# Attention's way out: last weights in the bias tile, last rows on VectorE, last projections in three banks, GpSimd's sums ahead of the gate fetches

## The edit

For the last pair alone (is_last) the spread weights are read into the bias tile, VectorE does the scaling of the old rows, the adds and the gain, and ScalarE copies the turned weights before two other copies. The last three projections go to banks 0, 4 and 3; that of the pair but two is done one turn earlier, in two parts, and the others no longer wait for the norm of the pair just before. 36 transposes without use are issued ahead of the last rows' transposes. The scratch of the hidden tiles' logits moves from the bias tile to spread_w. In the experts' part, sums of group 2 go ahead of the first gates' fetch and keep_ids, and sums of group 5 ahead of the second's.

```diff
@@ -379,6 +379,19 @@
             for e in range(DEPTH):
                 body(full + (DEPTH + e), lambda o: e + o < 0, lambda o: full + (DEPTH + 1 + min(0, e + o + 1)), True)
+        def is_last(edge, on, o):
+            return edge and on(o) and not on(o + 1)
+
+        def out_bank(edge, on, o):
+            if is_last(edge, on, o):
+                return bank[3]
+            if edge and on(o) and not on(o + 3):
+                return b_o if not on(o + 2) else bank[0]
+            return b_o
+
+        def weights_of(last):
+            return bias[:, :, :].rearrange("p (w g) q -> p w g q", w=2) if last else spread_w
+
         def done(eng, signal, n):
             eng.wait_ge(signal, n + 2)
@@ -417,16 +430,22 @@
                         sp.wait_ge(wo_done, 2)
                     sp.dma_start(wo_raw, io["wo"][:, half_wo(a), :]).then_inc(wo_in, 16)
-                def weights_in(n):
+                def weights_in(n, last):
+                    to = weights_of(last)
                     if isinstance(n, int) and n == 0:
                         sp.wait_ge(wo_done, 3)
                     sp.wait_ge(weight_out, n * 16 + 17)
                     alone(sp, passed)
-                    free(sp, o_ready[0], n)
-                    alone(sp, passed)
-                    free(sp, o_ready[1], n)
+                    if last:
+                        for c in range(NG):
+                            done(sp, biased[c], n)
+                            alone(sp, passed)
+                    else:
+                        free(sp, o_ready[0], n)
+                        alone(sp, passed)
+                        free(sp, o_ready[1], n)
                     for t in range(2):
-                        sp.dma_start(spread_w[t * DH:(t + 1) * DH, :, :, :].rearrange("p w g q -> p (w g q)"),
+                        sp.dma_start(to[t * DH:(t + 1) * DH, :, :, :].rearrange("p w g q -> p (w g q)"),
                                      keep["weight_dram"][t * 2 * KO:(t + 1) * 2 * KO, :]
                                      .rearrange("(o r) q -> o (r q)", o=1).to_broadcast([DH, 2 * KO * P]))\
                             .then_inc(weight_in, 16)
...
@@ -598,15 +617,15 @@
                         mask_bias(j - 3, 2)
                     if on(-3):
                         mask_bias(j - 3, 1)
-                    if on(-5):
+                    if on(-5) and not is_last(edge, on, -5):
                         scale_old(j - 5, 1)
                     if on(-7):
                         rms_root(j - 7)
-                    if on(-5):
+                    if on(-5) and not is_last(edge, on, -5):
                         add_new(j - 5, 0)
                     if on(-1):
                         key_root(j - 1)
-                    if on(-5):
+                    if on(-5) and not is_last(edge, on, -5):
                         add_new(j - 5, 1)
                     if edge and on(0) and j == 2:
                         pool.wait_ge(keep["consts_ready"], 1)
@@ -624,11 +643,11 @@
                         query_root(j)
                     if on(-3):
                         new_sums(j - 3, carry)
-                    if on(-6):
+                    if on(-6) and not is_last(edge, on, -6):
                         gain(j - 6)
                     if on(-3):
                         new_weight(j - 3)
-                    if on(-4):
+                    if on(-4) and not is_last(edge, on, -4):
                         scale_old(j - 4, 0)
                     if on(-2):
                         mask_bias(j - 2, 3)
...
@@ -761,11 +780,13 @@
                         key_parts(j - 2)
                     if on(-6):
                         square(j - 6)
+                    if is_last(edge, on, -3):
+                        weights(j - 3)
                     if on(-3):
                         probs_part(j - 3, 0)
                     if on(-3):
                         probs_part(j - 3, 2)
-                    if on(-3):
+                    if on(-3) and not is_last(edge, on, -3):
                         weights(j - 3)
                     if on(-3):
                         probs_part(j - 3, 1)
...
@@ -900,12 +921,27 @@
                     nc.vector.reciprocal(new[:, 1, :, :], total[:, 1, :].rearrange("p (g t) -> p g t", t=2))\
                         .then_inc(inv_ready, 1)
-                def scale_new(n, b):
+                def scale_new(n, b, last):
                     g = slice(b * 4, (b + 1) * 4)
+                    scaled = flat(weights_of(last)[:, 1, g, :])
                     dve.wait_ge(weight_in, n * 32 + 33)
                     done(dve, pv_ready[b], n)
-                    nc.vector.tensor_tensor(flat(spread_w[:, 1, g, :]), b_pv[b][:, :], flat(spread_w[:, 1, g, :]),
-                                            ALU.mult).then_inc(pv_scaled[b], 1)
+                    nc.vector.tensor_tensor(scaled, b_pv[b][:, :], scaled, ALU.mult).then_inc(pv_scaled[b], 1)
+
+                def last_rows(n, b, carry):
+                    g = slice(b * 4, (b + 1) * 4)
+                    to = weights_of(True)
+                    free(dve, o_ready[b], n)
+                    nc.vector.tensor_tensor(to[:, 0, g, :], state[:, bass.ds(carry, 1), g, :].rearrange("p o g t -> p (o g) t"),
+                                            to[:, 0, g, :], ALU.mult).then_inc(old_scaled[b], 1)
+                    done(dve, old_scaled[b], n)
+                    done(dve, pv_scaled[b], n)
+                    free(dve, oT_done[b], n)
+                    nc.vector.tensor_tensor(state[:, 1, g, :], to[:, 0, g, :], to[:, 1, g, :], ALU.add).then_inc(o_ready[b], 1)
+
+                def last_gain(n):
+                    done(dve, y_normed, n)
+                    nc.vector.tensor_tensor(y, y, keep["g_out"][:, :], ALU.mult).then_inc(y_ready, 1)
                 def out_parts(n, b):
                     g = slice(b * 4, (b + 1) * 4)
@@ -948,7 +984,7 @@
                 def logits_elsewhere(n):
                     done(dve, logits_kept, n)
-                    spare = bias[:, 0:NT * E // P, :].rearrange("p h j -> p (h j)").rearrange("p (t e) -> p t e", e=E)
+                    spare = spread_w[:, 0, :, :].rearrange("p g q -> p (g q)").rearrange("p (t e) -> p t e", e=E)
                     nc.vector.tensor_tensor(spare, keep["logits"][:, NONE, :].unsqueeze(1).to_broadcast([P, NT, E]),
                                             spread(keep["unseen"][:, :], [P, NT, E]), ALU.mult).then_inc(elsewhere, 1)
                     dve.wait_ge(elsewhere, 2)
...
@@ -970,13 +1008,17 @@
                     if on(-2):
                         query_parts(j - 2, 1)
                     if on(-4):
-                        scale_new(j - 4, 0)
+                        scale_new(j - 4, 0, is_last(edge, on, -4))
+                    if is_last(edge, on, -4):
+                        last_rows(j - 4, 0, carry)
                     if on(-3):
                         value_parts(j - 3)
                     if on(-3):
                         inverse(j - 3)
                     if on(-4):
-                        scale_new(j - 4, 1)
+                        scale_new(j - 4, 1, is_last(edge, on, -4))
+                    if is_last(edge, on, -4):
+                        last_rows(j - 4, 1, carry)
                     if on(0):
                         key_stats(j)
                         if edge and j == 0:
@@ -1022,6 +1064,8 @@
                             nc.vector.tensor_scalar(keep["null_bias"][:, :], keep["null_bias"][:, :], -1.0, None, ALU.mult)\
                                 .then_inc(keep["consts_ready"], 1)
                             dve.wait_ge(keep["consts_ready"], 1)
+                    if is_last(edge, on, -6):
+                        last_gain(j - 6)
                     if on(-6):
                         out_rows(j - 6)
                     if on(-1):
...
@@ -1105,15 +1149,16 @@
                     nc.tensor.transpose(b_w[0:4 * KO, 0:P], weight[:, :, :, :].rearrange("p t w g -> p (t w g)"),
                                         ident[:, :]).then_inc(weight_turned, 1)
-                def project(n):
+                def project(n, out, ks=range(KO)):
                     if isinstance(n, int) and n == 0:
                         pe.wait_ge(wo_done, 3)
                     done(pe, oT_done[0], n)
                     done(pe, oT_done[1], n)
-                    for k in range(KO):
-                        last = matmul3(nc, b_o[:, :], (oT_hi[:, k, :], oT_lo[:, k, :]),
+                    for k in ks:
+                        last = matmul3(nc, out[:, :], (oT_hi[:, k, :], oT_lo[:, k, :]),
                                        (keep["wo_hi"][:, k, :], keep["wo_lo"][:, k, :]), k == 0, k == KO - 1)
-                    last.then_inc(proj_ready, 1)
+                    if KO - 1 in ks:
+                        last.then_inc(proj_ready, 1)
                 def rows_turned(n):
```

(47 more changed lines are left out.)

## The program it belongs to

```python
def cond(x, attn_bias, mask, g_in, null_attn_bias, null_kv, Wq, Wkv, Wo, g_out):   # one key head
    b, n, _ = x.shape                                    # 16, 512 (512 features)
    xn = layernorm(x, g_in)
    q = (xn @ Wq).reshape(b, n, 16, 64).transpose(0, 2, 1, 3) * 64 ** -0.5
    kv = xn @ Wkv
    k = jnp.concatenate([nk, kv[..., :64]], axis=1)      # nk, nv: one row of null_kv in front
    v = jnp.concatenate([nv, kv[..., 64:]], axis=1)
    sim = jnp.einsum('bhid,bjd->bhij', q, k) + bias      # bias: null column, then 16x512x512
    sim = jnp.where(causal_mask, neg, sim)
    sim = jnp.where(mask_p[:, None, None, :], sim, neg)
    out = jnp.einsum('bhij,bjd->bhid', jax.nn.softmax(sim), v)
    out = out.transpose(0, 2, 1, 3).reshape(b, n, 1024) @ Wo
    return layernorm(out, g_out)

def ffn(x, norm_weight, router_weight, router_bias, fc1_weight, fc1_bias, fc2_weight, fc2_bias):
    xn = xf / jnp.sqrt(jnp.mean(xf * xf, -1, keepdims=True) + EPS) * norm_weight   # 8192 rows
    logits = xn @ router_weight.T + router_bias          # 16 experts
    probs = jax.nn.softmax(logits, axis=-1)
    _, idx = jax.lax.top_k(logits.T, 512)                # each expert takes its 512 best rows
    xe = xn[idx]
    h = jnp.einsum('ecd,efd->ecf', xe, fc1_weight) + fc1_bias[:, None, :]   # F = 2048
    y = jnp.einsum('ecf,edf->ecd', gelu(h), fc2_weight) + fc2_bias[:, None, :]
    gates = jnp.take_along_axis(probs.T, idx, axis=1)
    # rows weighted by gates, added up per row, divided by the sum of that row's gates

x = x + ffn(cond(x, ...))
```

## The kernel as it stood

| what | before |
|---|---|
| median of 3 runs | 2032.74 us (2030.89 to 2033.56) |
| the profiled execution | 2032.58 us, its span 2030.7 us |
| TensorE busy | 1909.7 us, 94% of the span |
| VectorE, ScalarE, GpSimd busy | 1528.7 us, 1320.7 us, 1224.9 us |
| mean granted clock | 0.982 |
| TensorE on the chain that ended last | 66% |

### One profiled run, no edit

How to read it: one execution, slowest core, us unless ns; L and a number is a source line. 1 busy time by engine, 2 the same in 40 slices (tenths; PEclk the granted TensorE clock), 3 DMA queues, 4 the chain that set the end, 5 groups by cost and what they waited for, 6 DMA issues and landing times.

```text
span 2030.7 us, 41958 instructions
## 1 busy us (share of the span) xinstructions
PE 1909.7 (94%) x12602; PEld 1698.6 (84%) x12602; DVE 1528.7 (75%) x2356; ACT 1320.7 (65%) x2624; POOL 1224.9 (60%) x1234
## 2 busy tenths in 40 slices
PE   3889999986779999999999999999999999999996
PEld 3778888875678899889989989898999889899995
DVE  5788988874876778777777877777787877777763
ACT  4667777752645766667666666766666676766663
POOL 2678877864045657475566747556674756667461
PEclk9999999997999999999999999999999999999998
DMA  6664444334833435252443525344352524435251
GB/s 256 232 195 139 126 126 137 104 80 136 276 84 110 113 122 140 93 151 88 145 114 119 150 83 150 92 141 114 119 150 83 150 89 144 106 127 141 93 130 32
DMA packets 90254, 263.12 MB, mean 130 GB/s; under 512 B 20593, under 2 KB 22353, under 8 KB 85073
## 3 DMA queue, kind: packets, MB, share of 16 engines
q1 hardware_dynamic: 70866, 211.44, 32.7%
q0 software_dynamic: 17024, 34.19, 8.9%
q10 hardware_dynamic: 2304, 16.78, 2.2%
HBM read 223.47 MB, written 55.60 MB: 137 GB/s over the span
## 4 chain that ended last, share of the span: by engine, by line
PE 66%; DVE 4%; ACT 2%; issue 2%; POOL 1%; DMA 0%; SPq 0%; DVEq 0%; ACTq 0%; POOLq 0%
PE experts_b_a L2237 17%; PE experts_b_y L252 11%; PE experts_b_y L253 11%; PE experts_b_y L254 11%; PE experts_b_b L2237 9%; PE experts_b_c L2237 4%; PE experts_b_turn L2217 1%; ACT experts_h L1747 1%; DVE experts_x_lo L1901 1%; PE experts_b_turn L2226 1%; PE experts_b_c L2226 1%; POOL experts_rows_meta L1556 0%; DVE experts_w_lo L1961 0%; POOL experts_rows L1569 0%; DVE experts_h_lo L1964 0%
## 5 line engine op out<-in xcount | busy, mean ns | idle before, releaser
L252 PE MATMUL experts_b_y<-experts_w_hi,experts_h_hi 128*128 128x512 f32 x1024 | 406.8, 397 | 0.0
L253 PE MATMUL experts_b_y<-experts_w_lo,experts_h_hi 128*128 128x512 f32 x1024 | 404.7, 395 | 0.0
L254 PE MATMUL experts_b_y<-experts_w_hi,experts_h_lo 128*128 128x512 f32 x1024 | 399.6, 390 | 0.0
L1531 POOL TENSOR_TENSOR experts_s_raw<-experts_w_raw 128x256 f32<-128x256 f32 x128 | 135.2, 1056 | 423.7 <-DMA experts_w_raw<-in_w 420.0
L2237 PE MATMUL experts_b_a<-experts_x_hi,experts_w_hi 128*128 (+1 forms) x1024 | 291.1, 284 | 12.2 <-ACT experts_u_copy L1715 6.2
L2237 PE MATMUL experts_b_a<-experts_x_hi,experts_w_lo 128*128 (+1 forms) x1024 | 290.6, 284 | 0.0
L2237 PE MATMUL experts_b_a<-experts_x_lo,experts_w_hi 128*128 (+1 forms) x1024 | 290.4, 284 | 0.0
L254 PEld LDWEIGHTS experts_b_y<-experts_w_hi,experts_h_lo 128*128 128x128 f32 x1024 | 192.7, 188 | 43.3
L2237 PEld LDWEIGHTS experts_b_a<-experts_x_hi,experts_w_hi 128*128 128x128 f32 x1024 | 195.4, 191 | 32.9 <-issue 8.4
L252 PEld LDWEIGHTS experts_b_y<-experts_w_hi,experts_h_hi 128*128 128x128 f32 x1024 | 194.6, 190 | 24.1
L253 PEld LDWEIGHTS experts_b_y<-experts_w_lo,experts_h_hi 128*128 128x128 f32 x1024 | 194.6, 190 | 21.2
(11 more groups left out here) (372 smaller groups left out, 5586.1 us busy)
## 6 DMA issues: line engine op xcount, KB each, us to landing
experts_w_raw<-in_w SPq DMA_DIRECT2D x256, 512.0 KB, 3.4
bias<-in_bias SPq DMA_DIRECT2D x68, 256.0 KB, 3.9
spread_w<-weight_dram SPq DMA_DIRECT2D x34, 512.0 KB, 6.4
xn_dram<-wq_hi ACTq DMA_DIRECT2D x16, 1024.0 KB, 7.1
attend_q_x<-in_x SPq DMA_DIRECT2D x17, 256.0 KB, 2.9
attend_k_x<-in_x SPq DMA_DIRECT2D x17, 256.0 KB, 5.8
xn_dram<-rows_y_xn SPq DMA_DIRECT2D x17, 256.0 KB, 4.4
experts_b_sb<-in_b SPq DMA_DIRECT2D x16, 256.0 KB
```

Of the source, the lines that this page charges most:

```text
L252: nc.tensor.matmul(out, lh, rh, start=first, stop=False)
L253: nc.tensor.matmul(out, lh, rl, start=False, stop=False)
L254: return nc.tensor.matmul(out, ll, rh, start=False, stop=last)
L1531: nc.gpsimd.tensor_tensor(s1, a21, a22, ALU.add).then_inc(s_done, 1)
```

## A guess before measuring

Past start-up the expert stage was taken as bound by TensorE, with the change acting where TensorE waits. 2032.7 - 5.5 (exit) - 8 (first expert) = 2019.2 us, range 2013 to 2026.5.

## Measured

Faster: a run takes 0.61% less time than it did.

The kernel takes 2019.90 us in the median of four launches (2014.53 to 2023.12) against 2032.97 us (2030.89 to 2033.56): 13.1 us less, ratio 0.9939 with a 95% interval of 0.992 to 0.9958 (this ratio and those below are the ones on record; they are not quotients of the two medians and differ a little from them). The profiled launch is the slowest of the four: 2023.12 us, span 2021.4 us, 9.3 us shorter than that of before.

A forecast was written before the change was run, and what follows sets the result against it.

The forecast's parts named there:

- the first expert: Start of the experts, paced by GpSimd: moving sums ahead of gate fetches saves 9.6 us at most, 8 taken.
- some other wait: First expert: the reason given for taking 8 us of a possible 9.6, as another wait should show.
- Group 2: First expert: its sums come after the gate fetches; moving them removes TensorE's 2.70 us idle before 600.54.
- Group 5: First expert: its sums start at 633.92 behind four gate fetches; moving them removes 3.5 us idle, about 1.4 + 2.0 of clock.
- The exit: Attention's end, a chain of one tile pair through every engine: net gain 5.5 us (2 to 9).
- weights 3.1 us sooner: Exit: the last weights, read into the bias tile once weight_dram is written, come some 3 us sooner.
- last projection: Exit: it starts at 471.65 after 3.61 us waiting for the previous pair's norm; its own bank allows near 466.5.
- The hidden logits: Exit: moving them takes 2.4 us ahead of the last statistics; the previous pair's chain then limits, and that is given back.
- the 36 transposes: Exit, ahead of the last turn: up to 9.8 us, about half at full clock, mostly filling a wait and raising the clock.
- its worst case: Previous pair's chain still limits the exit, low-clock transposes add 6 us, first expert's stalls pass to weight loads: about 2038 us.

The follow-up runs named there:

- the other occasion: The session of the follow-up runs, where the kernel before, unchanged, was measured again: 2026.82 us in the median of 21 launches (2022.71 to 2033.22).

## Review

### Why the prediction was right in its total, and where it was not

- **The main cause is GpSimd's order in the first expert.** With its sums moved ahead of the gate fetches and nothing else changed, the first expert (from the first gather of rows to the issue of expert 2's list) fell from 102.85 to 93.57 us and the launch to 0.9955 of the kernel before, 9.1 us. The prediction took 8 us of at most 9.6; 9.2 to 9.3 came. The discount for "some other wait" was wrong: no other wait showed, and TensorE was then busy for the whole of every 10 us from 600 to 660. The step between sums and TensorE, which the prediction left out, is ScalarE: it waited 4.39 and 5.59 us for the sums with a PSUM copy behind them that TensorE needed, and TensorE waited 6.2 us in all for that copy.
- **The prediction's split between the two groups of sums held.** Group 2: 2.7 us of idle forecast, 2.7 measured (from the first gather of rows to the issue of expert 1's list, 47.3 us before and 44.6 after). Group 5: 3.5 us of idle and 3.4 us of low clock forecast, 6.5 us measured (55.5 us from list to list before, 49.0 after). With group 5's sums put back, 4.9 us returned in the trace, 3.1 of idle and 1.7 of low clock.
- **Low clock was about half of what group 5 cost.** Before, TensorE idled 3.5 us, and the granted clock read 0.86 and then 0.80 in two stretches of 10 us, means of time at 1.2 and at 2.4 GHz; without the idle both read 1.00. The 2.7 us of idle before group 2 had no low clock behind it (1.00 from 600 to 610); but where attention's exit alone was changed, the same wait was 3.2 us long and 0.86 and 0.97 followed, 1.7 us. So a stall's price in clock is no constant: behind waits of 2.7 to 3.5 us it came to between 0 and 3.4 us. By the Trainium skill, "TensorE: Matmul & The Clock Gate", Part 1, the default state is the throttled one and activity releases it; the trace agrees, since the 3.5 us gap in the midst of dense work was followed by the low level, and work at it by the full one.
- **The exit was put too high, at 5.5 us.** With attention's exit alone changed the kernel took 0.998 of the time before, 4.1 us, but the interval, 1.2 to 6.9 us, holds the forecast. The traces tell more: the exit, up to routing's first copy, was 2.2 us shorter in the whole change and 2.0 with the exit alone changed. The steps up to the last rows came out nearly as forecast: weights 3.1 us sooner, last projection at 465.96 where 466.5 was forecast. The hidden logits did hold the last statistics, by some 1.5 us: the projection's last step ended at 473.3, they began at 474.8. Counted from the issue of the weights' load of the last pair but one, the last rows were ready 6.5 us sooner than before.
- **The step that failed is the 36 transposes**, of which the prediction said that "mostly they fill a wait of some 3 us" and to which it gave no cost of their own. By its own 9.8 us at low clock, or half at full, at least 1.9 us had to stick out. The gap was shorter still: logits at low clock (1.86 us) had taken most of the wait, the transposes began at 480.5, and the rows were ready at 481.6. They took 6.95 us and held the rows 5.8 us; the clock they brought up gave 1.3 back. Without them the exit was 50.04 us, 4.2 us shorter than with them and 6.4 shorter than before, and the kernel took 2011.57 us, 0.9915 of the time before. That the transposes could run at low clock and add 6 us stood in the prediction, but only in its worst case.
- **The total came out right, 2019.2 against 2019.9 us, by luck in part**: the two misses have opposite signs. The exit was over-priced by 1.4 us (3.3 by the trace), the first expert under-priced by about 1.2. And a match within 0.7 us is closer than the measurement, whose four launches spread over 8.6.
- **Open:** the launches of the kernel before, on the other occasion, spread over 10.5 us, with medians 6 us apart between the occasions. Between six traces, one of each kernel, the same code of the later experts took 1347.3 to 1358.5 us; most of this goes with TensorE's waits there, 0 to 7.3 us, mostly for a copy of ScalarE's, but what sets them off isn't shown. Routing, also the same code, took 74.8 to 78.4 us, with the granted clock moving in it. Which of the exit's parts (tile, engine, banks) gave its 6.4 us was not separated. Nor was it tried to put ScalarE's copy ahead of its work on the sums.

### What to carry to other kernels

On an engine that paces a start-up, order the work by who waits for it: four gate fetches of GpSimd, whose gates only scale an expert's output, and three small copies stood for 8.6 us (625.33 to 633.92) before sums that held TensorE up, and moving two groups' sums gave more than rebuilding attention's exit. Look also at what stands behind a wait: ScalarE waited for the sums, and a short copy behind it (0.37 us) was what TensorE lacked. Price work that only brings TensorE's clock up against the gap it stands in, at the low clock at which it begins: here 36 transposes of 0.19 us stood in a gap of one microsecond, 4.4 to 5.8 us stuck out, and 1.3 came back. A gain is only as good as the last wait behind it: check that each step made earlier is followed by one that can start earlier.

### What the runs showed of the hardware

**Some of GpSimd's sums and fetches take longer beside VectorE.** By the timeline of the kernel after, one sum took 2.72 us where the same line takes 0.73 at 635.24 (and 0.72 in the kernel before at 633.92, VectorE idle), and a gather's issue 2.83 us where its neighbours take 0.94; VectorE's wide operations, shown first, lie over both:
```profile
600.95 2.28 DVE L1880 TENSOR_TENSOR experts_hot_a<-experts_pos_a,experts_ids_a 128x2048 bf16<-128x2048 bf16 x1
...
626.72 2.83 DVE L1880 TENSOR_TENSOR experts_hot_a<-experts_pos_a,experts_ids_a 128x2048 bf16<-128x2048 bf16 x1
```
GpSimd's rows of the same kernel:
```profile
601.10 2.72 POOL L1584 TENSOR_TENSOR experts_s_raw<-experts_w_raw 128x256 f32<-128x256 f32 x1 [0.63 <-DMA experts_w_raw<-in_w]
...
627.55 2.83 POOL L1609 DMA_INDIRECT experts_rows_meta<-meta_dram,experts_ahead  x1 [0.15 <-issue]
630.68 0.94 POOL L1609 DMA_INDIRECT experts_rows_meta<-meta_dram,experts_ahead  x1 [0.30 <-issue]
...
635.24 0.73 POOL L1584 TENSOR_TENSOR experts_s_raw<-experts_w_raw 128x256 f32<-128x256 f32 x1
```
The Trainium skill, "GPSIMD Engine Reference", Specifications, has its SBUF interfaces shared with VectorE, with contention when a VectorE instruction has two SBUF inputs; both VectorE rows have two, and the trace agrees, with the GpSimd operation ending 0.6 to 0.8 us after VectorE's. It is not so for every overlap: the gather's issue at 630.68 took its 0.94 us though a VectorE operation with two SBUF inputs ran from 630.67 for 1.27 us. So a sum moved ahead can run slower than the row it was priced by: group 5's four took 5.8 us (621.62 to 627.40) against 2.9 (633.92 to 636.81) before. Here that cost nothing, as TensorE no longer waited for them.

**Transposes brought the clock up.** Behind 4.26 us of idle TensorE had the low clock, 0.50 in every microsecond from 480 to 486, while it made the logits of the pair before and, from 480.54, nothing but the 36 fp32 transposes; in their midst the clock rose, 0.83 from 486 to 487 and 1.00 after it. In two more traces with them, where they began at 479.39 and 481.34, it rose between 484 and 485.
